# Last edge group of each layer of a two-layer graph attention kernel: one 128-partition load instead of a 109-partition load and a single row

## The chip, the core and the metric

The kernel runs on one core of a Trainium2 chip. The metric is the device time of one execution in microseconds (us), median of three runs. The five engines are TensorE (PE in the profile), VectorE (DVE), ScalarE (ACT), GpSimd (POOL) and SyncE (SP). SP computes nothing here: it issues transfers. POOL issues indirect transfers (gathers). All operands are float32.

## The reference

Two layers of graph attention over 6,250 nodes and 106,250 edges, sorted by destination, width 128, then a residual sum and a layer norm:

```python
for l in range(2):
    hh = h @ W[l]
    rh = r_h @ Wr[l]                       # r_h: one row of 128 per edge (edge_attr)
    hs = hh[src]
    e = hs @ a[:d] + (hh @ a[d:2*d])[dst] + rh @ a[2*d:]
    e = where(e > 0, e, 0.01 * e)
    alpha = segment_softmax(e, dst, n)
    agg = segment_sum(alpha[:, None] * (hs + rh), dst, n)
    h = relu(agg + hh @ Loop[l])
return layernorm(x + h)
```

## The kernel before

**Tiling.** Edges are cut into groups of 13 x 128 = 1,664 (`K` = 13 tiles, `P` = 128). 106,250 edges need 64 groups per layer (`G`), numbered 0 to 63 here. Edge `13 p + t` of a group lies on partition `p` in tile `t`. Group 63 holds only 1,418 real edges: 109 partitions full (109 x 13 = 1,417) and one edge in the next. The source and destination lists are padded on the host to 64 whole groups, a padded edge having a destination that no output row matches; the edge rows (`edge_attr`) are not padded.

**Buffers.** `rows[:, slot, t, :]` holds a group: node rows of the sources in columns 0 to 127 (gathered), edge rows in 128 to 255, a one, and 128 columns `C_HOT:C_ROW` with the one-hot of the destination. There are four slots (`RING` = 4); group g uses slot g mod 4. `n` is `64 l + g + 1` in the semaphore counts.

**SP's queue, per group.** When TensorE has summed up the group that last used the slot (`summed_up`), SP issues: the source indices (L398), the edge rows (`load_edges`, L401), the mask row (L440), the group's window of 128 node rows (L446), and the store of the result of the group four before (L437); in layer 1 also the residual rows (L451). SP works through this list in order. For group 63 the edge rows come by another branch of `load_edges`: one DMA for the 109 full partitions (L407), and one for the single row of the next partition (L410). `row_uses` counts the additional DMA in the semaphore value that VectorE waits for. In layer 1's first turn SP issues, for each slot in turn, the loads of the new layer and then the store of one of the last four groups of layer 0 (L437).

**POOL's queue.** 13 gathers per group (L335), in three parts of 7, 4 and 2 tiles (`PARTS`), each part with a semaphore of its own. Before layer 1's first gather POOL waits until all 64 results of layer 0 are stored in `hidden`, since it gathers from there.

**VectorE, per group.** `score_group`: 13 products (L636) in the three parts, each part after its gathers; the leaky relu (L643), two scans inside a partition (L649, L650); part of the next group's one-hots (L620); in layer 1 the residual sum and the statistics of the group two before (`residual_sum`, L703 to L709); two scans across partitions after TensorE has laid the ends in a row (L659, L661); peaks (L669 to L678) and `lowered` (L681). The first product also waits for TensorE's score vectors of the group's window (L888). Group 63 has no next group, so no one-hots come inside its `score_group`.

**TensorE, per group**, in an order written out by hand in `body`. While the tiles of group g are summed (`add_edges`, L943) it does the means and output of group g-1 (L894, L900 to L902), lays the rows of group g+1 (`lay_rows`, L911 to L919, which waits for the scans L649/L650), adds the carried sums (L952), turns back the carried peaks of g+1 (L926), transposes the window of group g+2 (`turn_window`, L883, which waits for the window's DMA), takes the peak's rise of g+1 (L935, L936), scores the window of g+2 (L888) and does three filler products (`keep_warm`, L958). When group 62 is summed, `lay_rows` of group 63 stands later than elsewhere: after tile 12 of 13 (`rows_at = K - 1`).

**ScalarE** scales the one-hots by the edge weights (L1091) and copies from PSUM.

Of the kernel before, what the change touches and what calls it, by code (L numbers as in the profile page):

```python
# [25 lines left out]
D = 128  # L26
K = 13
RING = 4
# [13 lines left out]
def gnn_program(nc, x, src, dst, dst_flat, edge_attr, weights, rel_weights, att, loop_weights, out, plan):  # L42
    N, E, G, L = plan["nodes"], plan["edges"], plan["groups"], plan["layers"]
    GROUP = K * P
# [12 lines left out]
    with ExitStack() as ctx:  # L57
        def sb(name, shape, dt=F32):
            return ctx.enter_context(nc.sbuf_tensor(name, shape, dt))
# [4 lines left out]
        def sem(name):  # L64
            return ctx.enter_context(nc.semaphore(name))
# [50 lines left out]
        rows = sb("rows", [P, RING, K, C_PITCH])  # L116
# [66 lines left out]
        rows_loaded = [sem(f"rows_loaded{s}") for s in range(RING)]  # L183
# [57 lines left out]
        def node_table(l):  # L241
            return x if l == 0 else hidden

        def uses(l, turn):

            return l * TURNS + turn + 1

        def row_uses(l, turn, slot, short):

            extra = 1 if slot == (G - 1) % RING else 0  # L250
            return uses(l, turn) + l * extra + (extra if short else 0)


        TILE_STEPS = ("dst_float", "raw", "score", "spread_score", "spread_dst", "lay_out", "other_pen",
                      "same", "masked", "tile_peak", "new_peak", "lowered", "old_lowered", "repeats",
                      "alpha", "old_scale", "weigh", "add_up", "new_sums", "keep_peak", "is_repeat",
# [41 lines left out]
        def turns(eng, body):  # L298

            body(0, True, False)  # L300
            with eng.Fori(1, TURNS - 1) as turn:
                body(turn, False, False)
            body(TURNS - 1, False, True)
# [14 lines left out]
        def _(pool):  # L318
            for n, (tile, _, _, _) in enumerate(SELECTORS):
                nc.gpsimd.memset(tile[:], 0.0).then_inc(selectors, 1)  # L320
# [72 lines left out]

        @block.sync
        def _(sp):
            def load_edges(l, g, slot, n, short):

                sp.dma_start(src_idx[:, slot, :],  # L398
                             src[bass.ds(g, 1)].rearrange("o p t -> (o p) t")).then_inc(idx_loaded[slot], 16)
                if not short:  # L400
                    sp.dma_start(rows[:, slot, :, D:2 * D],  # L401
                                 edge_attr[bass.ds(g * GROUP, GROUP), :]
                                 .rearrange("(p t) d -> p t d", t=K)).then_inc(rows_loaded[slot], 16)
                    return
                left = E - g * GROUP
                full = left // K
                sp.dma_start(rows[0:full, slot, :, D:2 * D],  # L407
                             edge_attr[g * GROUP:g * GROUP + full * K, :]
                             .rearrange("(p t) d -> p t d", t=K)).then_inc(rows_loaded[slot], 16)
                sp.dma_start(rows[full:full + 1, slot, 0:left - full * K, D:2 * D],  # L410
                             edge_attr[g * GROUP + full * K:E, :]
                             .rearrange("(p t) d -> p t d", p=1)).then_inc(rows_loaded[slot], 16)

            sp.dma_start(dst_int[:], dst).then_inc(dst_loaded, 16)
            for slot in range(RING):
                load_edges(0, slot, slot, slot + 1, False)
            sp.dma_start(w_sb[:], weights.rearrange("l k n -> k l n")).then_inc(weights_loaded, 16)
            sp.dma_start(wr_sb[:], rel_weights.rearrange("l k n -> k l n")).then_inc(weights_loaded, 16)
            sp.dma_start(loop_sb[:], loop_weights.rearrange("l k n -> k l n")).then_inc(weights_loaded, 16)
# [5 lines left out]
            def grouped():  # L425
                def store(l, g, slot, n):

                    b = slot % 2
                    at = sp.value_load(base_int[0:1, bass.ds(g, 1)] if not isinstance(g, int)
                                       else base_int[0:1, g:g + 1], min_val=0, max_val=N)  # L430
                    sp.wait_ge(result_made, n)
                    sp.sem_inc(passed, 1)
                    if not (isinstance(n, int) and n == 1):
                        sp.wait_ge(stored, 16 * (n - 1))
                    sp.sem_inc(passed, 1)
                    to = out if l == L - 1 else hidden
                    sp.dma_start(to[bass.ds(at, P), :], result[b][:]).then_inc(stored, 16)  # L437

                def load_masks(g, slot):
                    sp.dma_start(mask_row[0:1, slot, :],  # L440
                                 row_masks[bass.ds(g, 1), :]).then_inc(mask_loaded[slot], 16)

                def load_window(l, g, slot, n):
                    at = sp.value_load(base_int[0:1, bass.ds(g, 1)] if not isinstance(g, int)
                                       else base_int[0:1, g:g + 1], min_val=0, max_val=N)
                    sp.dma_start(window[:, slot, :],  # L446
                                 node_table(l)[bass.ds(at, P), :]).then_inc(window_loaded[slot], 16)
                    if not (isinstance(g, int) and g < RING):
                        store(l, g - RING, slot, n - RING)
                    if l == L - 1:  # L450
                        sp.dma_start(residual[:, slot, :], x[bass.ds(at, P), :]).then_inc(residual_loaded[slot], 16)  # L451

                for l in range(L):
                    def body(turn, first, last):
                        for slot in range(RING):
                            g = RING * turn + slot
                            n = l * G + g + 1
                            if not first:
                                sp.wait_ge(summed_up, n - RING)
                                sp.sem_inc(passed, 1)  # L460
                                load_edges(l, g, slot, n, last and slot == RING - 1)
                            elif l > 0:

                                sp.wait_ge(summed_up, n - RING)
                                load_edges(l, g, slot, n, False)
                                load_masks(g, slot)
                                store(l - 1, G - RING + slot, slot, n - RING)
                                continue
                            load_masks(g, slot)
                            load_window(l, g, slot, n)  # L470
                        if first and l > 0:
                            sp.wait_ge(stored, 16 * G * l)
                            for slot in range(RING):
                                load_window(l, slot, slot, l * G + slot + 1)

                    turns(sp, body)
                for slot in range(RING):
                    store(L - 1, G - RING + slot, slot, L * G - RING + slot + 1)
                sp.wait_ge(stored, 16 * G * L)
# [42 lines left out]
        def _(dve):  # L522
# [91 lines left out]
            def grouped():  # L614
# [8 lines left out]
                def score_group(l, turn, slot, short, after_part, before_row):  # L623

                    g = RING * turn + slot
                    n = l * G + g + 1
                    b = slot % 2
                    next_slot, next_turn = step_on(slot, turn, 1)

                    dve.wait_ge(hot_made, 2 * n)  # L630
                    dve.wait_ge(rows_loaded[slot], 16 * row_uses(l, turn, slot, short))
                    dve.wait_ge(dst_scored, n)
                    for part, (t0, t1) in enumerate(PARTS):
                        dve.wait_ge(gathered[slot][part], 16 * (t1 - t0) * uses(l, turn))
# [88 lines left out]
                for l in range(L):  # L723
                    if l > 0:
                        dve.wait_ge(summed_up, l * G - RING + 1)
                    hots(0, 0, range(HALF_A))
                    hots(0, 0, range(HALF_A, K))
                    score_group(l, 0, 0, False, nothing, nothing)

                    def body(turn, first, last):  # L730
# [474 lines left out]
```

## Time and profile before

| | |
|---|---|
| median of 3 runs | 2188.47 us (2187.04 to 2188.85) |
| span of the profiled execution, first to last instruction | 2185.5 us |
| own time of the profiled execution | not given apart from its span |
| busy: PE / DVE / ACT / POOL | 1680.8 / 1516.2 / 760.8 / 1601.5 us |
| moved by DMA | 241.47 MB, mean 110 GB/s |
| gathers (L335) | 1664, about 950 to 970 ns each |
| edge-row loads | 126 of 128 partitions, 2 of 109 partitions, 2 of one row |

The span lies 3.0 us under the median of the runs; this is launch and end around the program, and everything below is reckoned inside the span. Layer 0 runs from the start to about 1086 us, layer 1 from there to the end. Times in rows are microseconds from the start of the span. "SPq" is SP's sequencer issuing a DMA; its duration is that of the issue and not of the transfer.

### The profile page before, as it was taken

The numbers are of one execution on the slowest core, as the hardware profiler recorded it, in microseconds if no ns is written. First come the engines' busy times: TensorE is split into PE (matmuls) and PEld (weight loads), VectorE is DVE, ScalarE is ACT, GpSimd is POOL, SyncE is SP. The second block draws the span as 40 slices with busy tenths as digits, with TensorE's granted clock in tenths as the row PEclk, the third lists the DMA queues.
The fourth block names the chain that finished last, engine by engine and source line by source line (L and its number), as shares of the span: only waits on it lengthen the run. The fifth ranks groups of instructions, "written<-read, shape, count | busy, mean of one in ns | idle before, by whom it ended". The sixth has DMA issues, their size and how long they took to land.

```text
span 2185.5 us, 36587 instructions
## 1 busy us (share of the span) xinstructions
PE 1680.8 (77%) x8063; PEld 1258.7 (58%) x8063; DVE 1516.2 (69%) x6848; ACT 760.8 (35%) x2625; POOL 1601.5 (73%) x1684
## 2 busy tenths in 40 slices
PE   3888787788778877887557788778778787887875
PEld 2666565566556665665445556556556555665664
DVE  7866766766767666766367777777777777777773
ACT  1433333333333333333223333333333333333342
POOL 7777777777777777777277777777777777777772
PEclk9999999999999999999869889989998999888898
DMA  5444444444444444443324444444444444444431
GB/s 132 126 108 123 108 111 120 108 111 120 108 110 122 107 123 108 107 123 80 102 73 112 126 110 112 126 110 112 111 125 109 113 127 108 110 119 118 110 100 32
DMA packets 333760, 241.47 MB, mean 110 GB/s; under 512 B 52548, under 2 KB 306776, under 8 KB 333720
## 3 DMA queue, kind: packets, MB, share of 16 engines
q1 hardware_dynamic: 280472, 131.88, 22.5%
q0 software_dynamic: 53248, 109.16, 19.9%
q8 instruction: 13, 0.21, 0.0%
q14 instruction: 27, 0.22, 0.0%
HBM read 232.37 MB, written 8.52 MB: 110 GB/s over the span
## 4 chain that ended last, share of the span: by engine, by line
POOL 65%; issue 22%; SPq 4%; PE 4%; DVE 3%; DMA 2%; POOLq 0%; ACT 0%; DVEq 0%
POOL rows L335 65%; SPq L410 4%; PE ps_sum L943 2%; DVE products L636 1%; DMA rows<-hidden,src_idx 1%; DMA src_idx<-src 0%; DMA rows<-x,src_idx 0%; DMA window<-x 0%; PE ps_row L958 0%; POOLq L357 0%; PE ps_sum L952 0%; PE ps_row L918 0%; PE ps_col L926 0%; PE ps_score L888 0%; DMA dst_int<-dst 0%
## 5 line engine op out<-in xcount | busy, mean ns | idle before, releaser
L636 DVE CUSTOM_DVE_ANT_0 products<-rows,ps_score 128x385 f32<-128x385 f32 x1664 | 816.3, 552 | 363.8 <-DMA rows<-hidden,src_idx 153.9
L335 POOL DMA_INDIRECT rows<-hidden,src_idx x832 | 805.8, 969 | 290.2 <-issue 252.6
L335 POOL DMA_INDIRECT rows<-x,src_idx x832 | 792.2, 952 | 253.3 <-issue 253.0
L943 PE MATMUL ps_sum<-rows,weighted 128*128 128x257 f32 x3328 | 976.3, 437 | 0.6 <-ACT weighted L1091 0.6
L943 PEld LDWEIGHTS ps_sum<-rows,weighted 128*128 128x128 f32 x3328 | 684.2, 218 | 174.2 <-ACT weighted L1091 38.1
L1091 ACT ACTIVATE weighted<-rows,alpha 128x128 f32<-128x128 f32 x1664 | 525.0, 390 | 4.2
L620 DVE TENSOR_SCALAR rows<-column,rel 128x128 f32<-128x128 f32 x1664 | 356.3, 298 | 5.0 <-issue 1.7
L918 PE MATMUL ps_row<-shift_down,run_fwd 128*1 128x128 f32 x256 | 57.1, 311 | 339.9 <-DVE run_bwd L650 339.9
L1059 ACT ACTIVATE window_t<-ps_turn 128x128 f32<-128x128 f32 x128 | 35.5, 278 | 749.1 <-PE ps_turn L883 749.1
L918 PEld LDWEIGHTS ps_row<-shift_down,run_fwd 128*1 128x1 f32 x256 | 10.9, 81 | 377.9 <-DVE run_bwd L650 377.4
L958 PE MATMUL ps_row<-w_sb,identity 128*128 128x256 f32 x744 | 186.6, 388 | 0.0
L675 DVE SCALAR_TENSOR_TENSOR peak_b<-head_pen,ps_col,peak_a 128x13 f32<-128x13 f32 x128 | 30.7, 240 | 203.0 <-PE ps_col L926 200.7
L1081 ACT ACTIVATE log_var<-mean_var,eps 128x1 f32<-128x1 f32 x64 | 18.8, 294 | 357.3 <-DVE mean_var L709 357.3
L958 PEld LDWEIGHTS ps_row<-w_sb,identity 128*128 128x128 f32 x744 | 135.0, 195 | 13.8
L636 DVE DVE_READ_ACCUMULATOR2_ANT score_raw<- 128x1 f32 x1664 | 138.2, 83 | 0.0
L935 PE MATMUL ps_col<-peak,from_last 128*128 128x1 f32 x252 | 48.3, 261 | 77.4 <-DVE peak L678 77.4
L1070 ACT ACTIVATE mean_t<-ps_turn 128x256 f32<-128x256 f32 x128 | 49.4, 386 | 152.0 <-PE ps_turn L894 139.2
L935 PEld LDWEIGHTS ps_col<-peak,from_last 128*128 128x128 f32 x252 | 38.1, 190 | 100.9 <-DVE peak L678 100.9
L926 PEld LDWEIGHTS ps_col<-ones,carried 1*128 1x128 f32 x512 | 66.9, 187 | 47.7 <-issue 44.4
L952 PE MATMUL ps_sum<-sums,carry_m 128*128 128x257 f32 x252 | 81.8, 409 | 0.0
L926 PE MATMUL ps_col<-ones,carried 1*128 1x1 f32 x512 | 77.7, 252 | 1.6 <-DVE carried L661 1.6
L883 PE MATMUL ps_turn<-identity,window 128*128 128x128 f32 x128 | 42.9, 335 | 32.8 <-DMA window<-hidden 20.0
(142 smaller groups left out, 1512.2 us busy)
## 6 DMA issues: line engine op xcount, KB each, us to landing
rows<-edge_attr SPq DMA_DIRECT2D x126, 832.0 KB
rows<-x,src_idx POOLq DMA_INDIRECT x832
rows<-hidden,src_idx POOLq DMA_INDIRECT x832
window<-x SPq DMA_DIRECT2D x64, 64.0 KB
hidden<-result SPq DMA_DIRECT2D x64, 64.0 KB
window<-hidden SPq DMA_DIRECT2D x64, 64.0 KB
residual<-x SPq DMA_DIRECT2D x64, 64.0 KB, 2.1
out<-result SPq DMA_DIRECT2D x64, 64.0 KB
```

What stands on the lines that cost most here:

```text
L335: nc.gpsimd.indirect_dma_start(rows[:, slot, t, 0:D], None, node_table(l)[0:N, :], bass.IndirectOffsetOnAxis(ap=src_idx[:, slot, t:t + 1], ...
L410: sp.dma_start(rows[full:full + 1, slot, 0:left - full * K, D:2 * D], edge_attr[g * GROUP + full * K:E, :] .rearrange("(p t) d -> p t d", ...
L620: ins = V.tensor_scalar(rows[:, slot, t, C_HOT:C_ROW], column[:], at, None, ALU.is_equal)
L636: ins = V.tensor_tensor_reduce(products[:, t, :], rows[:, slot, t, 0:C_ROW], ps_score[b][:, 0:C_ROW], 1.0, 0.0, ALU.mult, ALU.add, score_r ...
L918: T.matmul(ps_row[0:1, 0:P], run_fwd[:, b, K - 1:K], shift_down[:], start=False, stop=True)
L926: ins = T.matmul(ps_col[:, c:c + 1], carried[0:1, b, c * P:(c + 1) * P], ones[0:1, 0:1], start=True, stop=True)
L935: T.matmul(ps_col[:, 2:3], from_last[:], peak[:, 1 - b, K - 1:K], start=True, stop=False)
L943: ins = T.matmul(ps_sum[b][:, 0:C_HOT], weighted[:, b, t, :], rows[:, slot, t, 0:C_HOT], start=t == 0, stop=alone and t == K - 1)
L952: return T.matmul(ps_sum[b][:, 0:C_HOT], carry_m[b][:], sums[1 - b][:], start=False, stop=True)
L958: T.matmul(ps_row[:, 2 * P:4 * P], identity[:], w_sb[:, 0:2, :], start=True, stop=True)
L1070: A.activation(mean_t[:], ps_turn[:, 0:2 * D], ACT.Copy).then_inc(mean_t_made, 1)
L1091: A.activation(weighted[:, b, t, :], rows[:, slot, t, C_HOT:C_ROW], ACT.Copy, scale=alpha[:, b, t:t + 1]).then_inc(weighted_made, 1)
```

## The change

The host pads the edge rows with zeros from 106,250 to 106,496 rows, so that group 63 is whole. Every group's edge rows, group 63's too, are loaded by the one DMA over 128 partitions and 13 tiles. The short branch and the additional semaphore count go. Line numbers of SP's DMAs shift by 6 to 16; no other instruction is added, removed or moved.

```diff
-        def row_uses(l, turn, slot, short):
-
-            extra = 1 if slot == (G - 1) % RING else 0
-            return uses(l, turn) + l * extra + (extra if short else 0)
...
-            def load_edges(l, g, slot, n, short):
+            def load_edges(g, slot):
 
                 sp.dma_start(src_idx[:, slot, :],
                              src[bass.ds(g, 1)].rearrange("o p t -> (o p) t")).then_inc(idx_loaded[slot], 16)
-                if not short:
-                    sp.dma_start(rows[:, slot, :, D:2 * D],
-                                 edge_attr[bass.ds(g * GROUP, GROUP), :]
-                                 .rearrange("(p t) d -> p t d", t=K)).then_inc(rows_loaded[slot], 16)
-                    return
-                left = E - g * GROUP
-                full = left // K
-                sp.dma_start(rows[0:full, slot, :, D:2 * D],
-                             edge_attr[g * GROUP:g * GROUP + full * K, :]
+                sp.dma_start(rows[:, slot, :, D:2 * D],
+                             edge_attr[bass.ds(g * GROUP, GROUP), :]
                              .rearrange("(p t) d -> p t d", t=K)).then_inc(rows_loaded[slot], 16)
-                sp.dma_start(rows[full:full + 1, slot, 0:left - full * K, D:2 * D],
-                             edge_attr[g * GROUP + full * K:E, :]
-                             .rearrange("(p t) d -> p t d", p=1)).then_inc(rows_loaded[slot], 16)
...
-                    dve.wait_ge(rows_loaded[slot], 16 * row_uses(l, turn, slot, short))
+                    dve.wait_ge(rows_loaded[slot], 16 * uses(l, turn))
...
-        "edge_attr": edge_attr,
+        "edge_attr": np.pad(edge_attr, ((0, padded - edges), (0, 0))),
```

## Rows read from the trace of the kernel before

**Rows 1.** The profile's page: its chain of waits, by engine and by line.

```profile
POOL 65%; issue 22%; SPq 4%; PE 4%; DVE 3%; DMA 2%; POOLq 0%; ACT 0%; DVEq 0%
```

**Rows 2.** Timeline of SP, group 63 of layer 0: start us, us, what.

```profile
1011.82 40.54 SPq L410 DMA_DIRECT2D rows<-edge_attr  x1
1053.66 0.37 SPq L446 DMA_DIRECT2D window<-x  x1
```

**Rows 3.** The same of layer 1, and the issues of L401 (min/median/max ns).

```profile
2111.70 40.25 SPq L410 DMA_DIRECT2D rows<-edge_attr  x1
L401 SPq DMA_DIRECT2D rows<-edge_attr x126: 545/585/679, 1.7 to 2094.1; - x126
```

**Rows 4.** Timeline of POOL: last gather of layer 0, first and last of layer 1.

```profile
1048.77 0.95 POOL L335 DMA_INDIRECT rows<-x,src_idx  x1 [0.30 <-issue]
1086.66 0.94 POOL L335 DMA_INDIRECT rows<-hidden,src_idx  x1 [36.95 <-DMA hidden<-result]
2144.80 0.94 POOL L335 DMA_INDIRECT rows<-hidden,src_idx  x1 [0.30 <-issue]
```

**Rows 5.** Timeline of PE, layer 0: window 62 without a stall, then window 63.

```profile
1028.95 0.33 PE L883 MATMUL ps_turn<-identity,window 128*128 128x128 f32 x1
1031.78 1.46 PE L943 MATMUL ps_sum<-rows,weighted 128*128 128x257 f32 x6
...
1056.69 0.48 PE L883 MATMUL ps_turn<-identity,window 128*128 128x128 f32 x1 [11.20 <-DMA window<-x]
1060.80 1.63 PE L943 MATMUL ps_sum<-rows,weighted 128*128 128x257 f32 x6
1068.14 0.38 PE L918 MATMUL ps_row<-shift_down,run_fwd 128*1 128x128 f32 x2
```

**Rows 6.** The same of layer 1 (window 63), and VectorE's scan after it.

```profile
2155.95 0.47 PE L883 MATMUL ps_turn<-identity,window 128*128 128x128 f32 x1 [14.54 <-DMA window<-hidden]
2167.32 0.38 PE L918 MATMUL ps_row<-shift_down,run_fwd 128*1 128x128 f32 x2
2167.95 0.41 DVE L659 TENSOR_TENSOR_SCAN carried<-mask_row,ps_row 1x128 f32<-1x128 f32 x1 [2.30 <-PE ps_col L919]
```

**Rows 7.** Timeline of POOL, DVE and PE, group 62 of layer 0: last gather, last two products, row laid.

```profile
1032.41 0.94 POOL L335 DMA_INDIRECT rows<-x,src_idx  x1 [0.30 <-issue]
1038.27 0.56 DVE L636 CUSTOM_DVE_ANT_0 products<-rows,ps_score 128x385 f32<-128x385 f32 x1 [0.53 <-DMA rows<-x,src_idx]
1039.88 0.38 PE L918 MATMUL ps_row<-shift_down,run_fwd 128*1 128x128 f32 x2 [2.58 <-DVE run_bwd L650]
```

**Rows 8.** The same kinds of rows of group 62, layer 1, with the residual sum.

```profile
2128.47 0.94 POOL L335 DMA_INDIRECT rows<-hidden,src_idx  x1 [0.30 <-issue]
2134.24 0.56 DVE L636 CUSTOM_DVE_ANT_0 products<-rows,ps_score 128x385 f32<-128x385 f32 x1 [0.48 <-DMA rows<-hidden,src_idx]
2135.71 1.33 DVE L620 TENSOR_SCALAR rows<-column,rel 128x128 f32<-128x128 f32 x6
2136.87 0.28 DVE L703 SCALAR_TENSOR_TENSOR summed<-ps_out,residual 128x128 f32<-128x128 f32 x1
2137.73 0.38 DVE L659 TENSOR_TENSOR_SCAN carried<-mask_row,ps_row 1x128 f32<-1x128 f32 x1
```

**Rows 9.** Group 54: edge load, last gather more than 6 us later, its products.

```profile
895.78 0.59 SPq L401 DMA_DIRECT2D rows<-edge_attr  x1
...
901.97 0.94 POOL L335 DMA_INDIRECT rows<-x,src_idx  x1 [0.30 <-issue]
904.52 0.56 DVE L636 CUSTOM_DVE_ANT_0 products<-rows,ps_score 128x385 f32<-128x385 f32 x1 [0.27 <-DMA rows<-x,src_idx]
```

**Rows 10.** Group 60: edge load just ahead of the gather that VectorE waits for.

```profile
991.52 0.56 SPq L401 DMA_DIRECT2D rows<-edge_attr  x1
992.19 0.94 POOL L335 DMA_INDIRECT rows<-x,src_idx  x1 [0.30 <-issue]
997.40 0.56 DVE L636 CUSTOM_DVE_ANT_0 products<-rows,ps_score 128x385 f32<-128x385 f32 x1 [4.54 <-DMA rows<-x,src_idx]
```

More of the change, by code:

```diff
@@ L395, in _ @@
         def _(sp):
-            def load_edges(l, g, slot, n, short):
+            def load_edges(g, slot):
                 sp.dma_start(src_idx[:, slot, :],
                              src[bass.ds(g, 1)].rearrange("o p t -> (o p) t")).then_inc(idx_loaded[slot], 16)
-                if not short:
-                    sp.dma_start(rows[:, slot, :, D:2 * D],
-                                 edge_attr[bass.ds(g * GROUP, GROUP), :]
-                                 .rearrange("(p t) d -> p t d", t=K)).then_inc(rows_loaded[slot], 16)
-                    return
-                left = E - g * GROUP
-                full = left // K
-                sp.dma_start(rows[0:full, slot, :, D:2 * D],
-                             edge_attr[g * GROUP:g * GROUP + full * K, :]
+                sp.dma_start(rows[:, slot, :, D:2 * D],
+                             edge_attr[bass.ds(g * GROUP, GROUP), :]
                              .rearrange("(p t) d -> p t d", t=K)).then_inc(rows_loaded[slot], 16)
-                sp.dma_start(rows[full:full + 1, slot, 0:left - full * K, D:2 * D],
-                             edge_attr[g * GROUP + full * K:E, :]
-                             .rearrange("(p t) d -> p t d", p=1)).then_inc(rows_loaded[slot], 16)
             sp.dma_start(dst_int[:], dst).then_inc(dst_loaded, 16)
             for slot in range(RING):
-                load_edges(0, slot, slot, slot + 1, False)
+                load_edges(slot, slot)
             sp.dma_start(w_sb[:], weights.rearrange("l k n -> k l n")).then_inc(weights_loaded, 16)
@@ L460, in body @@
                                 sp.sem_inc(passed, 1)
-                                load_edges(l, g, slot, n, last and slot == RING - 1)
+                                load_edges(g, slot)
                             elif l > 0:
                                 sp.wait_ge(summed_up, n - RING)
-                                load_edges(l, g, slot, n, False)
+                                load_edges(g, slot)
                                 load_masks(g, slot)
```

## The prediction

> **What bounds the kernel now.** I read the chain of waits first, then the timeline of each engine around the places it names. The chain is mostly POOL's gathers and the issue gaps between them, and 4% of it is SP's sequencer [rows 1]. SP computes nothing, so a share of the chain that belongs to it is worth opening. It is two instructions: the issue of the single-row DMA L410, 40.54 us in layer 0 and 40.25 us in layer 1 [rows 2, 3], 80.8 us or 3.7% of the span. The 126 issues of the 128-partition load take a median of 585 ns [rows 3]. The single row is 0.5 KB, so what it waits for is not its own data. The DMA ahead of it in the queue has 109 partitions x 13 runs = 1,417 runs of 512 B; a whole group has 1,664 and delays nobody.
>
> The timeline then shows who pays. Behind L410 in SP's list stands the window load of group 63 (L446), which goes out at 1053.66 [rows 2]. TensorE comes to the transpose of that window at 1056.69 - 11.20 = 1045.49 and waits 11.20 us; in layer 1 it comes at 2155.95 - 14.54 = 2141.41 and waits 14.54 us [rows 5, 6]. The window's score vectors, VectorE's products of group 63 and all that follows hang on it. POOL does not wait in this time: its last gather of layer 0 starts at 1048.77, and then it stands idle for 36.95 us until layer 0's last result is stored; its last gather of layer 1 starts at 2144.80 [rows 4]. So both stalls lie at a layer's end, where nothing makes up for them, and most of each 40 us lies beside gathers that go on anyway.
>
> **The change, part by part.** I follow one event, the laying of group 63's row on TensorE (L918), which is at 1068.14 in layer 0 and at 2167.32 in layer 1 [rows 5, 6]. From there to the layer's end the work is a fixed sequence (carried scans, peaks, weights, the last sums, output, store), which the change does not touch and which waits for no SP load. Whatever L918 gains, the layer gains.
>
> *The issue.* L407 and L410 go, one 128-partition load of about 0.6 us comes [rows 3]. The mask row, the window and the store behind it go out some 40 us earlier, about 1012 to 1015 in layer 0, and the window is in memory long before 1045.49. **The wait of TensorE goes entirely.** The load itself is 17% larger (1,664 runs), but it comes in a layer's stretch where POOL sets the pace, as 126 others do; its cost on the path is nothing while the gathers of groups 61 to 63 cover it. Without that cover it would be at most the 5 us or so by which a load just issued holds a gather up, below.
>
> *TensorE without the wait.* For window 62 the way from L883 to the first L943 behind it is 1031.78 - 1028.95 = 2.83 us; for window 63 it is 4.11, with the wait just over [rows 5]. From that L943 to L918 it is 1068.14 - 1060.80 = 7.34 us [rows 5]. So TensorE could be at L918 by 1045.49 + 2.83 + 7.34 = 1055.66, and in layer 1 by 2141.41 + 10.17 = 2151.58. Taken alone this gives 12.5 + 15.7 = 28.2 us.
>
> *The gathers.* L918 also needs VectorE's scans, and these the last two gathered tiles. How long is it from the start of the last gather to the products that need it? In group 62 it is 1038.27 - 1032.41 = 5.86 us, in layer 1 5.77 us [rows 7, 8], both under the one transfer of 109 partitions. In group 54, whose gather starts over 6 us after its edge load, it is 904.52 - 901.97 = 2.55 us [rows 9]. In group 60, with the edge load issued 0.7 us before, it is 5.21 us [rows 10]. So a gather lands 2.5 us or so after its start when no edge load is in flight, and some 5 when one is. After the change the edge load of group 63 is over by the middle of group 61's gathers; the next one (layer 1, slot 0) goes out when group 60 is summed, the one after when group 61 is, which is just before TensorE comes to window 63 (1045.49 - 2.9, the 2.9 from the next paragraph, so about 1042), over 6 us before the gather at 1048.77. In layer 1 there is no next load. I take 2.55 us for group 63 in both layers, because its case is nearest to rows 9; 5.86 us is the other end.
>
> *The gathers of groups 61 and 62* land earlier too, and TensorE waits for group 62's scans (2.58 us at L918) [rows 7]. The last pair of products of group 62 could start at 1032.41 + 2.55 = 1034.96, not 1038.27, so 3.3 us earlier at most and not at all at least; the third part of the products then stands behind the second, and I take 2.9. TensorE's own time for L918 of group 63 becomes 1055.66 - 2.9 = 1052.8, and 2148.7 in layer 1.
>
> *The sum.* From the last pair of products to L918 it is 1039.88 - 1038.27 = 1.61 us [rows 7]. Layer 0: 1048.77 + 2.55 + 1.61 = 1052.9 by the gathers, 1052.8 by TensorE; the later holds, **gain 1068.14 - 1052.9 = 15.2 us**. In layer 1 I follow VectorE one step further, to the scan L659 (before: 2167.95 [rows 6]), since `residual_sum` stands ahead of it and loses its cover. From the last pair to the end of the scans it is 2135.71 - 2134.24 = 1.47 us, the residual sum takes 2137.73 - 2136.87 = 0.86 us [rows 8]. So L659 is at 2144.80 + 2.55 + 1.47 + 0.86 = 2149.7, **gain 18.3 us**; by TensorE it would be 2148.7 + 0.6 = 2149.3. What is late next is thus the last gather of each layer, POOL's own pace, and nothing of SP. Together 33.5 us, span 2185.5 - 33.5 = 2152.0, and with the 3.0 us by which the median of the runs stands over the span, **2155.0 us**.
>
> The semaphore value, the host's padding and the padded edges' rows (zeros where old rows stood, with one-hots that match no output row) cost nothing on the chip: no instruction is added on VectorE, TensorE or POOL.
>
> *Weighed against the notes.* The row shows 40.54 us for what stands behind 1,417 runs [rows 2]. The Trainium skill (page "DMA: Bandwidth & Descriptors", section "Why a DMA increments its semaphore by 16 and not by 1") says that a DMA runs on the largest number of engines up to 16 that divides its outer sizes; 109 is prime, so that would be one engine, and 128 gives 16. The same page's specifications give an engine about 27 GiB/s. By that figure the 725,504 bytes would be through in an estimated 25 us; SP would be free at 1037, ahead of TensorE at 1045.49, and the change would be worth only what the gathers give. The trace's own 40.54 us and the 11.20 us wait decide against that figure here.
>
> **The rivals.**
>
> *Late gathers.* The last gather of each layer keeps landing 5.8 us after its start, because something other than the 109-partition load holds it (the pair of groups at a layer's end). For it: rows 7 and 8 are the nearest in place. Against it: group 54 shows 2.55 us in the same loop [rows 9]. Layer 0: 1048.77 + 5.86 + 1.61 = 1056.2, gain 11.9. Layer 1: 2144.80 + 5.77 + 2.33 = 2152.9, gain 15.0. Time 2188.5 - 26.9 = 2161.6 us.
>
> *The stall stays.* The change does not do what it says: SP's queue is full at this place whatever is issued, and the mask row or the window takes the 40 us instead. For it: the row that is slow is not the large DMA but the one behind it. Against it: 126 loads of more runs, each with the same DMAs behind, none of which is slow. Time 2188.5 us.
>
> *The whole of it.* All 80.8 us of issue are on the path, as the chain has it. Against it: POOL issues gathers until 1048.77 and 2144.80 [rows 4], and group 63 can't be scored before they land. Time 2107.7 us.
>
> *Slower.* The padded edge tensor lies elsewhere in HBM and its loads hinder the gathers in every group, on POOL, the engine that sets the pace. 1,664 gathers turn a plus of 0.02 us each into 33 us, so from there the gain is gone, and at 0.04 us each the time is about 2188 us + 33 = 2221 us. For it: POOL has no slack in either layer. Against it: nothing in the loop's loads changes but an address.
>
> **How the numbers follow.** The forecast, 2155.0 us within about 2, gets 0.85; with it stands the middle case in which the gathers of groups 61 and 62 give nothing to TensorE, 2188.5 - 28.2 = 2160.3 us. Late gathers get 0.09, the stall that stays 0.03, the whole of it 0.01, slower 0.02. The range reaches down by the spread of the runs and 1 us for what I rounded, to 2152.5, and up to the late gathers, to 2161.6. About 0.2% (4.4 us) is what a measurement of this kernel can tell from no change; every gain above is far over it. Faster 0.95, same 0.03, slower 0.02.
>
> **What would show it right or wrong.** In the profile after: no issue of SP over 1 us that is not a wait for a result; the window's transpose of group 63 with no wait for its DMA in either layer; POOL's idle time between the layers down from 36.95 to about 21.8 us; the last two products of groups 62 and 63 some 2.55 us after their last gather's start (5.8 would be the late gathers); the pace of POOL, 1048.77 - 1032.41 = 16.4 us a group [rows 4, 7], unchanged. It is wrong if POOL's gathers get longer on average, if TensorE still waits at L918 of group 63 by microseconds after VectorE's scans could be done, or if the gain of one layer is far from the other's.

## The result and the profile after

The changed kernel takes 2151.89 us, the median of four runs (2149.17 to 2155.12), against 2188.66 us of the kernel before beside it (2187.04 to 2193.28): a ratio of 0.9828, 95% interval 0.9810 to 0.9846, or 36.8 us less. The forecast was 2155.0 with a range from 2152.5 to 2161.6. So the sign was right, and the time lies 0.6 us below the range. The profiled execution has a span of 2147.3 us and its own time is 2149.17.

**SP.** The timeline of SP after the change, at the edge load of group 63 in layer 0 (start us, us, what). It answers to [rows 2]:

```profile
1010.35 0.56 SPq L394 DMA_DIRECT2D rows<-edge_attr  x1
1010.96 0.81 SPq L424 DMA_DIRECT2D mask_row<-row_masks  x1
1012.73 0.35 SPq L430 DMA_DIRECT2D window<-x  x1
```

The one load of 128 partitions is issued in 0.56 us, and the window goes out at 1012.73, where it went out at 1053.66 before. In the chain of waits, SP's sequencer is down from 4% [rows 1] to nothing:

```profile
POOL 71%; issue 24%; DVE 2%; PE 2%; DMA 1%; POOLq 1%; ACT 0%; SPq 0%; DVEq 0%
```

**TensorE, VectorE and POOL at the end of layer 0.** These rows answer to [rows 4, 5]; the renumbered lines are L867 (window transpose, was L883), L902 (the row laid, was L918), L620 (products, was L636), L329 (gathers, was L335):

```profile
1041.27 0.33 PE L867 MATMUL ps_turn<-identity,window 128*128 128x128 f32 x1
1047.42 0.94 POOL L329 DMA_INDIRECT rows<-x,src_idx  x1 [0.30 <-issue]
1049.98 0.56 DVE L620 CUSTOM_DVE_ANT_0 products<-rows,ps_score 128x385 f32<-128x385 f32 x1
1051.58 0.38 PE L902 MATMUL ps_row<-shift_down,run_fwd 128*1 128x128 f32 x2 [0.23 <-DVE run_bwd L634]
1070.10 0.94 POOL L329 DMA_INDIRECT rows<-hidden,src_idx  x1 [21.74 <-DMA hidden<-result]
```

The transpose has no wait in its brackets; before it had 11.20 us. From the last gather's start to the last two products it is 2.56 us, from there to the row 1.60 us, and POOL stands idle for 21.74 us instead of 36.95. Layer 1 looks the same, against [rows 6]:

```profile
2118.79 0.33 PE L867 MATMUL ps_turn<-identity,window 128*128 128x128 f32 x1
2125.13 0.94 POOL L329 DMA_INDIRECT rows<-hidden,src_idx  x1 [0.30 <-issue]
2127.57 0.56 DVE L620 CUSTOM_DVE_ANT_0 products<-rows,ps_score 128x385 f32<-128x385 f32 x1 [0.38 <-DMA rows<-hidden,src_idx]
2129.89 0.38 DVE L643 TENSOR_TENSOR_SCAN carried<-mask_row,ps_row 1x128 f32<-1x128 f32 x1
```

**Where the 38.2 us of span went.** I cut both spans at POOL's gathers and compare piece by piece. The loop of layer 0 ends 1.35 us earlier (last gather at 1047.42, not 1048.77). The gap to layer 1's first gather is 22.68 us, not 37.89: **15.2 us**. The loop of layer 1 takes 2125.13 - 1070.10 = 1055.0 us, not 2144.80 - 1086.66 = 1058.1: 3.1 us. From the last gather to the end of the span it is 22.2 us, not 40.7: **18.5 us**. The two ends of layers give 33.7 us; the forecast had 15.2 and 18.3. The other 4.5 us come out of the loops, where the change only moves an address. Whether they belong to it is the first question of the experiments.

The ends are cut once more by the view of windows (columns: stretch, its length, busy time of PE, PEld, DVE, ACT and POOL with instructions, granted TensorE clock, DMA share, GB/s). First the two ends of the kernel before, then of the changed one:

```profile
1048.77:1086.66 37.89, 23.90 (x119) 18.97 (x119) 11.45 (x54) 12.53 (x43) 0.94 (x1) 0.84 0.40 109
2144.80:2185.50 40.70, 22.92 (x111) 18.01 (x111) 12.03 (x53) 13.42 (x46) 0.94 (x1) 0.79 0.07 20
```

```profile
1047.42:1070.10 22.68, 16.38 (x91) 12.55 (x89) 8.14 (x39) 8.34 (x29) 0.94 (x1) 1.00 0.34 92
2125.13:2147.30 22.17, 15.31 (x81) 11.49 (x80) 8.61 (x38) 9.06 (x32) 0.94 (x1) 0.97 0.06 16
```

TensorE had 119 matmuls left after the last gather of layer 0 before, and 91 now: that is the work which the stall had pushed behind the gathers. The gain lies ahead of the point at which group 63's row is laid. Behind it layer 0's end takes 18.52 us before and after (from 1068.14 and from 1051.58), and from the scan of layer 1 to the end of the span it is 17.5 and 17.4 us.

### The profile page after: what moved, and what is told of

Same layout as the page of the kernel before. It is cut to its first block, busy times and chain, and to the rows that moved or that the text cites. A ratio compares the mean times of both kernels' runs of the same rounds, so it can differ in the third digit from the quotient of the medians.

```text
span 2147.3 us, 36599 instructions
## 1 busy us (share of the span) xinstructions
PE 1687.3 (79%) x8063; PEld 1261.8 (59%) x8063; DVE 1519.6 (71%) x6848; ACT 760.4 (35%) x2625; POOL 1596.7 (74%) x1684
## 4 chain that ended last, share of the span: by engine, by line
POOL 71%; issue 24%; DVE 2%; PE 2%; DMA 1%; POOLq 1%; ACT 0%; SPq 0%; DVEq 0%
POOL rows L329 71%; DVE products L620 1%; PE ps_sum L927 1%; POOLq L351 0%; DMA dst_int<-dst 0%; DMA hidden<-result 0%; POOLq L295 0%; DMA window<-x 0%; DMA rows<-x,src_idx 0%; DMA rows<-hidden,src_idx 0%; DVE rows L604 0%; POOLq L349 0%; PE ps_sum L936 0%; DMA src_idx<-src 0%; PE ps_score L872 0%
## 5 line engine op out<-in xcount | busy, mean ns | idle before, releaser
L620 DVE CUSTOM_DVE_ANT_0 products<-rows,ps_score 128x385 f32<-128x385 f32 x1664 | 816.6, 553 | 327.3 <-DMA rows<-hidden,src_idx 144.3
L329 POOL DMA_INDIRECT rows<-hidden,src_idx x832 | 802.7, 965 | 275.0 <-issue 253.3
L329 POOL DMA_INDIRECT rows<-x,src_idx x832 | 790.7, 950 | 253.6 <-issue 253.0
L902 PE MATMUL ps_row<-shift_down,run_fwd 128*1 128x128 f32 x256 | 56.6, 308 | 328.5 <-DVE run_bwd L634 328.5
L902 PEld LDWEIGHTS ps_row<-shift_down,run_fwd 128*1 128x1 f32 x256 | 10.9, 81 | 366.6 <-DVE run_bwd L634 366.6
L620 DVE DVE_READ_ACCUMULATOR2_ANT score_raw<- 128x1 f32 x1664 | 140.7, 85 | 0.0
L919 PE MATMUL ps_col<-peak,from_last 128*128 128x1 f32 x252 | 48.2, 261 | 79.7 <-DVE peak L662 79.7
L1082 ACT ACTIVATE alpha<-lowered 128x13 f32<-128x13 f32 x128 | 27.5, 215 | 99.7 <-DVE lowered L665 99.3
```

The lines of the kernel that those rows point to most:

```text
L329: nc.gpsimd.indirect_dma_start(rows[:, slot, t, 0:D], None, node_table(l)[0:N, :], bass.IndirectOffsetOnAxis(ap=src_idx[:, slot, t:t + 1], ...
L620: ins = V.tensor_tensor_reduce(products[:, t, :], rows[:, slot, t, 0:C_ROW], ps_score[b][:, 0:C_ROW], 1.0, 0.0, ALU.mult, ALU.add, score_r ...
L902: T.matmul(ps_row[0:1, 0:P], run_fwd[:, b, K - 1:K], shift_down[:], start=False, stop=True)
L919: T.matmul(ps_col[:, 2:3], from_last[:], peak[:, 1 - b, K - 1:K], start=True, stop=False)
```

## The experiments

Every run is a whole kernel. Ratios are to the kernel before on the same chip. Two theories stood against each other about the size, and several about the mechanism.

**The changed kernel again** (no edit). Theory: the loops' 4.5 us are spread from one execution to the next. Rival: the padded tensor's place in memory makes the gathers quicker.

> The changed kernel once more. What is open: its tails came out as forecast (L918 of group 63, now L902, at 1051.58 us, and the scan L659, now L643, at 2129.89), but POOL came to its last gather of layer 0 1.35 us earlier than before and lost another 3.1 us less in layer 1. Theory A (spread): the pace of the loop differs by some us from execution to execution whatever the kernel; here the stretch from POOL's first to its last gather lies anywhere between 1043 and 1046 us in layer 0 and 1054 and 1061 in layer 1, and the time between 2149 and 2156 us. Theory B (the padded tensor lies better in HBM): it is again at least 1 us in layer 0 and 2 us in layer 1 under the 1044.5 and 1058.1 of the kernel before.

Measured: 2156.86 us, median of five (2152.34 to 2162.18), ratio 0.9856 (0.9838 to 0.9874); the kernel before had 2188.68 us, median of 23 runs, from 2184.10 to 2194.01. The profiled span is 2155.6 us, 8.3 us more than the first time, for the same program. Its two ends of layers, from the last gather on:

```profile
1048.11:1070.69 22.58, 16.40 (x91) 12.58 (x89) 8.14 (x39) 8.36 (x29) 0.94 (x1) 1.00 0.34 92
2129.91:2155.60 25.69, 16.83 (x70) 12.28 (x68) 8.75 (x38) 7.93 (x27) 0.94 (x1) 0.76 0.05 14
```

The last end takes 25.69 us at a granted clock of 0.76, where it took 22.17 us at 0.97, and layer 1's loop takes 1059.2 us instead of 1055.0. Of the 3.5 us in the last end, 3.1 lie behind the scan (20.6 us from there to the end, at a clock of 0.75, where it was 17.4 at 0.96). So both the loop and the last end move by 3 to 4 us from execution to execution, and the rival fails: layer 1's loop is now longer than the 1058.1 us of the kernel before. The three runs shown ahead of the prediction (2187.04 to 2188.85) had not shown that.

**Padding alone** (the kernel before, its short loads kept):

```diff
-        "edge_attr": edge_attr,
+        "edge_attr": np.pad(edge_attr, ((0, padded - edges), (0, 0))),
```

> The kernel before with nothing changed but the padding of the edge rows on the host; the last group is still loaded by 109 partitions and a single row. Theory A (spread): the two issues of about 40 us stand, TensorE waits about 11 and 14 us, time as before, 2187 to 2193 us. Theory B (placement): the loop gains its 4 us, time 2184 us or less, POOL's stretches 1043 and 1055 us.

Measured: 2187.71 us, median of 12 (2182.71 to 2193.12), ratio 0.9996 (0.9985 to 1.0007). The issue behind the 109-partition load is as long as before:

```profile
1008.36 40.22 SPq L410 DMA_DIRECT2D rows<-edge_attr  x1
```

Padding is worth nothing by itself, in the time of the whole kernel.

**Without padding, the tail in other pieces**: 96 partitions, then 13, then the single row (and the semaphore value raised to fit):

```diff
-                sp.dma_start(rows[0:full, slot, :, D:2 * D],
...
+                for p0, p1 in ((0, 96), (96, full)):
+                    sp.dma_start(rows[p0:p1, slot, :, D:2 * D],
...
```

> No padding; the 109 partitions of the last group are loaded by two DMAs, 96 and 13 partitions, and the single row by a third. Theory of the one queue (109 partitions go through one DMA engine, 96 and 13 go through many): no issue over 1 us, the tails as in the changed kernel, time within 3 us of it (2149 to 2156). Theory of the placement: about 4 us slower than the changed kernel. Theory that a load of less than 128 partitions or the single row is slow in itself: the 40 us issues stay and the time is about 2188.

Measured: 2159.12 us, median of four (2158.26 to 2159.85), ratio 0.9865 (0.9849 to 0.9881). SP's timeline:

```profile
1010.01 1.73 SPq L408 DMA_DIRECT2D rows<-edge_attr  x2
1011.80 0.39 SPq L411 DMA_DIRECT2D rows<-edge_attr  x1
1012.23 0.24 SPq L441 DMA_DIRECT2D mask_row<-row_masks  x1
```

Three DMAs instead of two, with the single row still there, and no stall: neither the number of DMAs nor the 0.5 KB row is the cause. Its ratio lies inside the interval of the changed kernel's second and third set of runs, so the gain is had without padding.

**The row first, then the 109 partitions** (the two `dma_start` calls change places):

> The kernel before with the single row issued ahead of the 109 partitions. Queue theory: the single row now issues in about 0.6 us, the 109 partitions in 0.8, and the next DMA behind them, the 2 KB mask row (otherwise 0.2 to 0.9 us), takes about 40 us; time as before, 2187 to 2193. Rival (the single-row DMA is slow in itself, through its shape): it takes 40 us again in its new place, and the mask row stays under 1 us.

Measured, one run: 2186.89 us beside 2185.48 of the kernel before.

```profile
1010.63 0.32 SPq L407 DMA_DIRECT2D rows<-edge_attr  x1
1011.00 0.78 SPq L410 DMA_DIRECT2D rows<-edge_attr  x1
1011.82 40.74 SPq L440 DMA_DIRECT2D mask_row<-row_masks  x1
```

The stall moves to the mask row: whatever stands next behind the 109-partition load is held.

**The window ahead of the load** (index, mask row and window first, then the 109 partitions and the row, then the store):

```diff
-                                load_edges(l, g, slot, n, last and slot == RING - 1)
+                                if last and slot == RING - 1:
+                                    load_index(g, slot)
+                                    load_masks(g, slot)
+                                    load_window(l, g, slot, n,
+                                                lambda: load_edges(l, g, slot, n, True, index=False))
+                                    continue
+                                load_edges(l, g, slot, n, False)
```

This takes away the wait that the prediction prices and leaves the slow transfer.

> The kernel before, but for group 63 SP issues index, mask and window first, and then the 109 partitions and the single row. If only SP's blocked issue cost time, TensorE's 11.2 and 14.5 us waits go and late gathers remain: 2161.6 us. If the transfer through one queue is itself late, the 109 partitions land about 41 us after their issue at 1013, at 1054 to 1055 us, VectorE's first product of group 63 starts there and not at 1058.69, and from there its 13 products and scans take 6.9 us: L918 at about 1061.5, gain 6.6 us in a layer, 2175 us.

Measured: 2186.97 us, median of 12 (2182.36 to 2192.40), ratio 0.9992 (0.9980 to 1.0003). The expectation missed by 12 us. Timelines of SP, PE and DVE:

```profile
1011.54 0.82 SPq L411 DMA_DIRECT2D rows<-edge_attr  x1
1012.41 40.79 SPq L414 DMA_DIRECT2D rows<-edge_attr  x1
...
1046.56 0.33 PE L894 MATMUL ps_turn<-identity,window 128*128 128x128 f32 x1
...
1057.29 0.56 DVE L647 CUSTOM_DVE_ANT_0 products<-rows,ps_score 128x385 f32<-128x385 f32 x1 [9.55 <-DMA rows<-edge_attr]
...
1064.18 0.59 PE L929 MATMUL ps_row<-shift_down,run_fwd 128*1 128x128 f32 x2 [1.74 <-DVE run_bwd L661]
```

TensorE's wait is gone, as meant. But VectorE now waits 9.55 us for the 109-partition load itself, and its products start 1057.29 - 1011.54 = 45.75 us after that load was issued (2157.71 - 2113.47 = 44.2 us in layer 1). In the kernel before, the products of this group started at 1058.69 and 2157.95, so they won only 1.4 and 0.2 us. Right behind the window's wait stood a second one of almost the same end. I had taken the transfer's end as that of the stalled issue, 41 us; it ends some 4 us later. The times at which semaphores are updated, which the trace also holds, say so directly: here the 109-partition load's last update comes at 1056.99, 45.5 us after its issue, and the single row's at 1057.17. In the kernel before, the two come at 1056.10 and 1056.29 (2155.37 and 2155.54 in layer 1), so that the window alone could have won 2.4 us at most on the products of either layer.

That is one part of why the time did not change. The row of group 63 was laid at 1064.18 and not at 1068.14, 4.0 us earlier, as TensorE had done its other work in the meantime, and layer 1's scan came 2.3 us earlier. What follows then took longer. The windows from the laid row to layer 1's first gather, of the kernel before and of this one (columns as above):

```profile
1068.14:1086.66 18.52, 12.45 (x69) 9.79 (x68) 4.68 (x24) 6.89 (x23) 0.00 (x0) 1.00 0.37 102
```

```profile
1064.18:1085.59 21.41, 16.09 (x68) 12.36 (x68) 4.68 (x24) 6.89 (x23) 0.00 (x0) 0.79 0.33 89
```

The same work took 2.9 us more at a granted clock of 0.79 instead of 1.00; TensorE had stood idle for 5.12 and 1.74 us shortly ahead of the row. In layer 1 the stretch behind the scan is 21.5 us at 0.74 instead of 17.5 at 0.96. So in this profile the 6.3 us won up to there in the two layers stand against 6.9 us lost behind it at the lower clock.

**What the length of the stall follows.** Three kernels are the changed one with the last group's load cut into other pieces (group 63 is whole in the padded tensor, so any cut can be tried; each of the three covers every real edge of the group):

```diff
+PIECES = ((0, 112), (112, 113))
...
+                for p0, p1 in PIECES:
+                    sp.dma_start(rows[p0:p1, slot, :, D:2 * D],
...
```

> Padded edge rows; the last group by 112 partitions (112 = 16 x 7) and one row behind them. Queue theory: no issue over 1 us, spans as in the changed kernel (2147 to 2154). Rival (single row slow in itself, or fewer than 128 partitions slow): 40 us issues stay.

> Padded edge rows; the last group by 127 partitions (a prime) and the last partition by itself (13 runs). Queue theory: 1,651 runs through one engine, so the issue behind takes about 40.5 x 1651 / 1417 = 47 us and not 40.5; TensorE's waits become about 18 and 21 us; span about 2185 + 13 = 2198. Rival (the 128-partition size is what matters, or the stall is of fixed length): 40 us or nothing.

> Padded edge rows; the last group by 106 partitions (2 x 53, two engines) and 4 more. Queue theory: 1,378 runs on two engines, 689 each; the issue behind takes about half of 40.5, some 18 to 20 us, and ends near 1031 us, before TensorE comes to window 63: no wait there in either layer, gathers of group 61 late but those of 62 and 63 nearly on time; span within 3 us of the changed kernel. Rival (any count under 128 blocks for 40 us): span as before.

One run each: 2160.15 us (112 + 1 partitions), 2203.29 us (127 + 1) and 2155.36 us (106 + 4). The issues of both pieces in sum, one row for each kernel in this order, and the window's transpose of the second and third:

```profile
1009.14 1.69 SPq L407 DMA_DIRECT2D rows<-edge_attr  x2
```

```profile
1010.37 48.12 SPq L407 DMA_DIRECT2D rows<-edge_attr  x2
...
1062.57 0.47 PE L880 MATMUL ps_turn<-identity,window 128*128 128x128 f32 x1 [17.54 <-DMA window<-x]
```

```profile
1013.00 19.08 SPq L407 DMA_DIRECT2D rows<-edge_attr  x2
...
1044.52 0.33 PE L880 MATMUL ps_turn<-identity,window 128*128 128x128 f32 x1
```

The first DMA of such a pair takes some 0.8 us (0.82 in the row of L411 above). So the second is held for about 47.3 us behind 127 x 13 = 1,651 runs, 40.5 us behind 1,417, 18.3 us behind 106 x 13 = 1,378, and for nothing behind 112 x 13 = 1,456. By the number of runs alone 106 should be held about as long as 109 and 112 a little longer; neither is. The Trainium skill (page "DMA: Bandwidth & Descriptors", section "Why a DMA increments its semaphore by 16 and not by 1") says that a DMA is spread over the largest number of engines up to 16 that divides the outer sizes of its two sides. That gives one engine to 109 and 127, two to 106 and sixteen to 112 and 96, and these rows agree with it: per engine it is 1,651, 1,417 and 689 runs, held for 28.7, 28.6 and 26.6 ns each. The updates of the loads' semaphores agree too. A load of 128 partitions lands in 16 updates (in the changed kernel from 1015.52 to 1016.21, under 6 us after its issue), the one of 109 has one update at its issue (1012.14) and a single one at its landing (1056.10), and the pair of 106 and 4 lands in six, two and four by that rule. The 19 us stall cost nothing, as SP was free again long before TensorE came to the window (1032.1 against 1044.52, and 2115.5 against 2125.23 in layer 1).

The 127-partition cut loads more runs through one DMA and ends slower than the kernel before, by 17.8 us for one run against one; it is also over every run of the kernel before in any job. TensorE's waits for the window became 17.54 and 22.35 us (expected: about 18 and 21), and the span is 3.5 us over the 2198 expected, of which 3.4 lie in layer 1's loop. With one run for each of these cuts, a difference of a few microseconds between the two that do not stall says nothing.

**Where the spread comes from, and the changed kernel a third time.** In each profile layer 1's loop is longer than layer 0's, by 12 to 16 us in the runs of the changed kernel. The gathers of layer 0 are 0.94 us long but for three to six; in layer 1 between 20 and 30 take 1.2 to 1.74 us, all but at most one in a profile the seventh or eighth of a group. Layer 1 differs in its table (written by the first layer), and in `before_row()` standing with three more VectorE operations ahead of the scans (the residual sum and its statistics).

> The changed kernel a third time, as the base for the three kernels beside it. Spread theory: median between 2149 and 2162 us, layer 1's stretch of gathers 1055 to 1061 us, with 20 to 30 gathers of over 1.2 us in it, none in layer 0 past its start.

> The changed kernel, but layer 1 gathers its source rows from x and not from hidden, so the second layer's result leaves out the first layer's output in its source term. What is asked: in layer 1, 20 to 30 gathers take 1.2 to 1.74 us and not 0.94, all of them the 7th or 8th of their group, and their number sets the loop's pace. Theory M (memory: rows of hidden, freshly written, are slower to gather): they vanish, layer 1's stretch comes down to layer 0's 1043 to 1045.6, time 12 to 16 us lower. Theory V (VectorE: its block of seven one-hots stands in another relation to POOL in layer 1, since the residual sum stands between the blocks): they stay, 15 to 30 of them, time as in the changed kernel.

> The changed kernel with VectorE's residual sum of layer 1 (three operations, about 0.9 us) moved from ahead of the carried scans to behind the seven one-hots, so that scans and one-hots follow as in layer 0. Theory V: the gathers of over 1.2 us vanish or fall to a few, layer 1's stretch falls by up to 15 us, time about 2140 to 2150. Theory M: nothing moves by more than the spread, 2149 to 2162.

> The changed kernel with the residual sum moved the other way, to right behind the two scans inside a partition and ahead of both blocks of one-hots. Theory V: the two blocks again follow each other as in layer 0, the long gathers fall to a few, time about 2140 to 2150. Theory M: as the changed kernel, 2149 to 2162. A third way: TensorE finds the carried row a microsecond later and nothing else moves.

The edits:

```diff
-                            rows[:, slot, t, 0:D], None, node_table(l)[0:N, :],
+                            rows[:, slot, t, 0:D], None, x[0:N, :],
```

```diff
                         hots(next_slot, next_turn, range(HALF_A))
-                    before_row()
...
                     if not short:
                         hots(next_slot, next_turn, range(HALF_A, K))
+                    before_row()
```

The last kernel has `before_row()` ahead of the first block of one-hots instead. Measured in one job, with the kernel before at 2189.20 us (11 runs, 2181.95 to 2197.08):

| kernel | us, median (runs) | lowest to highest | ratio (95%) | long gathers, layer 1, in the profile |
|---|---|---|---|---|
| changed kernel | 2159.31 (6) | 2157.26 to 2161.33 | 0.9868 (0.9845 to 0.9891) | 30 |
| layer 1 gathers from `x` | 2158.05 (4) | 2157.12 to 2158.50 | 0.9863 (0.9834 to 0.9893) | 26 |
| residual sum late | 2140.29 (5) | 2138.94 to 2143.15 | 0.9783 (0.9758 to 0.9809) | 2 |
| residual sum early | 2142.57 (5) | 2141.94 to 2147.13 | 0.9794 (0.9769 to 0.9820) | 5 |

The table has no part in it. The order of VectorE's operations has: in the changed kernel (first job's profile, around 1192 us) and with the residual sum late,

```profile
1191.28 0.28 DVE L687 SCALAR_TENSOR_TENSOR summed<-ps_out,residual 128x128 f32<-128x128 f32 x1
...
1192.76 1.43 DVE L604 TENSOR_SCALAR rows<-column,rel 128x128 f32<-128x128 f32 x7
1192.98 1.70 POOL L329 DMA_INDIRECT rows<-hidden,src_idx  x1 [0.30 <-issue]
```

```profile
1308.04 1.53 DVE L604 TENSOR_SCALAR rows<-column,rel 128x128 f32<-128x128 f32 x7
1308.92 0.94 POOL L329 DMA_INDIRECT rows<-hidden,src_idx  x1 [0.30 <-issue]
1309.49 0.27 DVE L687 SCALAR_TENSOR_TENSOR summed<-ps_out,residual 128x128 f32<-128x128 f32 x1
```

The long gather starts 0.22 us into VectorE's block of seven one-hots; in the same kernel one that starts at 1209.97, 0.05 us into such a block, takes 0.94 us. In layer 1 every gather of over 1.2 us runs beside a block of one-hots, in these profiles of all four kernels. But the place at which the two meet does not decide it alone. Of the layer 1 gathers that start 0.15 to 0.46 us into a block of seven, 20 of 26 are long in the changed kernel (third profile), and 1 of 22 with the residual sum late; in layer 0 of the changed kernel it is 3 of 29. In the pages' groups, for the changed kernel (third profile) and the late residual sum (count, then busy us and mean ns of one):

```profile
L329 POOL DMA_INDIRECT rows<-hidden,src_idx x832 | 808.5, 972 | 274.8 <-issue 253.3
```

```profile
L329 POOL DMA_INDIRECT rows<-hidden,src_idx x832 | 790.0, 949 | 276.1 <-issue 253.3
```

That is 18.5 us of POOL's own busy time in layer 1, and the medians differ by 19.0 us. **The version with the residual sum late beats both kernels**: 48.9 us under the kernel before in that job. How a VectorE block lengthens a gather is not settled: the runs show that the residual sum ahead of the scans and the seven one-hots brings it on, not why, and no run shows what is contended for.

## Why the prediction was right, and where it failed

**Right: the stall, and that the change removes it.** The 109-partition load holds the issue behind it, and TensorE's wait of 11.20 and 14.54 us is gone. The row order, the cut sizes and the padding alone speak against the other readings: the stall goes with the engines that the last load is spread over, not with the row, the count of DMAs or the padding.

**Right: "What is late next is the last gather of each layer".** For group 63, forecast 2.55 us from the last gather to the last products, measured 2.56 and 2.44; forecast 1.61 us from there to the row, measured 1.60; layer 1, products to scan, forecast 2.33, measured 2129.89 - 2127.57 = 2.32. The late gathers (5.86 us) did not come true, so they were under the one transfer of 109 partitions, as rows 9 had suggested. For group 62, where the forecast had 2.55 too, it was 2.94 us in layer 0 (1034.13 - 1031.19) and 4.52 in layer 1 (2113.33 - 2108.81), there because the products had waited for the window's scores until 2108.03; neither was on the path to the end. One reading was too large without harm: an edge load just issued holds a gather up by 5.21 - 2.55 = 2.7 us [rows 9, 10], not by 5.

**Right in size in that execution, in part by luck: 15.2 and 18.3 us.** Measured 15.2 and 18.5. The step "Whatever L918 gains, the layer gains" takes what follows the row as of fixed length. It is not: from layer 1's scan to the end the changed kernel took 17.4 us at a granted clock of 0.96, 20.6 at 0.75 and 19.8 at 0.77 in its three profiles, and the first of them matched the 17.5 us of the kernel before. Layer 0's end was not constant before either: 37.9 us from the last gather, 34.5 with padding alone and 36.7 with the row first, which are as slow as the kernel before. Over these three profiles the two ends together take 77.5 to 78.6 us, and in the three of the changed kernel 44.9, 48.2 and 47.0. That is 31.2 us less on average, where the sum had 33.5, and close to what the medians below give.

**Incomplete: the wait that the sum removes.** The working names the window alone as the thing that group 63 waits for. The 109-partition load itself lands so late that group 63's products could start only 1.4 and 0.2 us earlier without the window's wait, and with the window moved ahead of it the time did not change (ratio 0.9992). The sum came out because the change removes both. Had it been another one, say the window moved ahead, the same working would have promised about 27 to 33 us and been wrong. The waits in the trace of before do not show this second one, since VectorE came to it only after the first; the load's last semaphore update at 1056.10, 2.6 us ahead of the products, does, and the length of the stall was a hint.

**Failed: the step from the sum to the time, and the range.** Three terms of it were mis-sized.

- *The 3.0 us "by which the median of the runs stands over the span".* An execution's own time stands 1.8 to 1.9 us over its span (2149.17 and 2147.3 in the profile after, the same in the later ones). By that, the other 1.1 us was one execution against a median.
- *The loops, put at no change ("the pace of POOL ... unchanged").* In the profiled execution they took 4.5 us less. That is spread and no effect: over the same six profiles the two loops together take 2100.2 to 2102.9 us in the kernels that stall and 2098.1 to 2106.3 in the changed one.
- *The range's lower end, "the spread of the runs and 1 us".* It rests on three runs 1.8 us apart. The kernel before took 2181.95 to 2197.08 us in 38 runs over three jobs.

From the forecast of 2155.0 the profiled execution is 5.8 us away: 1.1 by the first term, 4.5 by the loops and 0.2 by the two ends. The median of its four runs is 2.7 us over it, 2151.89, and so 0.6 us below the range. The last end moves with TensorE's granted clock, and the loops move too; the first four runs of the changed kernel were among its five quickest. Over all three jobs the changed kernel has a median of 2157.26 us (15 runs, 2149.17 to 2162.18) and the kernel before 2188.77, which is 31.5 us less. The medians of the changed kernel in the three jobs are 2151.89, 2156.86 and 2159.31, so a range of about 5 us to each side of the sum was what such a kernel needed. That the first job fell outside the range is chance; that the range was too narrow to allow for it is not.

**The row against the rate.** I took the trace's 40.54 us for 1,417 runs over the estimated 25 us. The 47.3 us for 1,651 runs and the 44 to 46 us to the load's landing bear that out: 725,504 bytes in about 45 us are 16 GB/s for the one engine, beside the gathers. The figure weighed there was that of the Trainium skill (page "DMA: Bandwidth & Descriptors", Specifications), about 27 GiB/s an engine; for runs of 512 B in this kernel the measurement decides.

## What to carry to other kernels

Look at the partition count of every tail load: in this kernel 109 and 127, both prime, and 106, twice a prime, held the next DMA on their queue for 40, 47 and 18 us, and 112 and 128 did not; cutting the load into a multiple of 16 and a rest (here 96 + 13) does as well as padding. When a wait is removed, ask what else lands at the same time: the price of a wait is the distance to the next one behind it, here 2.4 us at most on the products of a layer for the window alone, nothing of it left in the time, and some 31 us when both go. Look at the granted clock of a stretch before taking its length as fixed. Take the spread of a kernel from many runs before giving a range in single microseconds, and split the span at its pacing engine to see what a change did and what only moved.

## What the runs showed that I had not expected

- The 109-partition load lands 44 to 46 us after its issue, although the issue behind it is released after 41 us.
- The end of a layer, which does not depend on any load, took 22.17 us at a granted clock of 0.97 and 25.69 us at 0.76 in the same program; L902 took 0.38 us in the first and 0.58 us in the second, for two matmuls.
- POOL's gather issues, 0.94 us each, grow to 1.2 to 1.74 us beside some of VectorE's blocks of one-hots, 20 to 30 times in layer 1, and three small VectorE operations in another place take nearly all of that away and give 19 us, over half of what the change itself gave.
